# The second half of a chunk's tokens runs four slots behind the first; small loads on SyncE, four weight splits on GpSimd

## What was changed

The job table moves: `wo` 1 from slot 5 to 9, `xa` 1 from slot 8 to 14 (right before `up` 4), `up` 4 to 7 and `down` 2 and 3 later accordingly, `down` 3 into slot 6 of the chunk after the next. The statistics and the normalisation of the second half follow (slots 10 and 11 instead of 7), and so do SyncE's reload and store of that half. In the last chunk `down` 2 and 3 go between the last transposes and values. Ten small loads move from ScalarE's queue to SyncE's, and the low parts of the weights wq1, wo, wq2 and wq3 are made by GpSimd instead of VectorE.

```diff
 JOBS = {
-    0: [(OLD, ("up", 7)), (NOW, rope("q", 1, 1))],
-    1: [(OLD, ("down", 2)), (NOW, rope("q", 1, 2))],
-    2: [(OLD, ("down", 3)), (NOW, rope("q", 1, 3))],
+    0: [(OLD, ("up", 6)), (NOW, rope("q", 1, 1))],
+    1: [(OLD, ("up", 7)), (NOW, rope("q", 1, 2))],
+    2: [(NOW, rope("q", 1, 3)), (OLD, ("down", 2))],
     3: [(NOW, rope("q", 2, 0)), (NOW, rope("k", 2))],
     4: [(LAST, ("ot", 0)), (LAST, ("ot", 1)), (NOW, rope("q", 2, 1))],
-    5: [(LAST, ("wo", 0)), (LAST, ("wo", 1)), (NOW, rope("q", 2, 2))],
-    6: [(NOW, rope("q", 2, 3))],
+    5: [(NOW, rope("q", 2, 2)), (LAST, ("wo", 0))],
+    6: [(NOW, rope("q", 2, 3)), (OLD, ("down", 3))],
     7: [(NOW, rope("q", 3, 0)), (NOW, rope("k", 3))],
-    8: [(NOW, rope("q", 3, 1)), (LAST, ("xa", 0)), (LAST, ("xa", 1))],
-    9: [(LAST, ("up", 0)), (LAST, ("up", 1)), (NOW, rope("q", 3, 2))],
-    10: [(LAST, ("up", 2)), (LAST, ("up", 3)), (NOW, rope("q", 3, 3)), (NEXT, ("xn", 0))],
-    11: [(NEXT, ("xn", 1)), (LAST, ("down", 0)), (NEXT, rope("k", 0))],
-    12: [(LAST, ("down", 1)), (NEXT, rope("q", 0, 0)), (NEXT, rope("q", 0, 1))],
-    13: [(LAST, ("up", 4)), (NEXT, rope("q", 0, 2)), (NEXT, ("vt", 0))],
-    14: [(LAST, ("up", 5)), (LAST, ("up", 6)), (NEXT, rope("q", 0, 3)), (NEXT, ("vw", 0))],
+    8: [(NOW, rope("q", 3, 1)), (LAST, ("xa", 0))],
+    9: [(NOW, rope("q", 3, 2)), (LAST, ("wo", 1)), (LAST, ("up", 0))],
+    10: [(LAST, ("up", 1)), (NOW, rope("q", 3, 3)), (NEXT, ("xn", 0))],
+    11: [(NEXT, ("xn", 1)), (LAST, ("up", 2)), (LAST, ("up", 3)), (NEXT, rope("k", 0))],
+    12: [(LAST, ("down", 0)), (NEXT, rope("q", 0, 0)), (NEXT, rope("q", 0, 1))],
+    13: [(LAST, ("down", 1)), (NEXT, rope("q", 0, 2)), (NEXT, ("vt", 0))],
+    14: [(LAST, ("xa", 1)), (LAST, ("up", 4)), (LAST, ("up", 5)), (NEXT, rope("q", 0, 3)), (NEXT, ("vw", 0))],
     15: [(NEXT, rope("k", 1)), (NEXT, rope("q", 1, 0))],
 }
-LAST_OF_FINAL = {11: [("down", 0)], 12: [("down", 1), ("up", 4)], 13: [("up", 5), ("up", 6), ("up", 7)],
-                 14: [("down", 2), ("down", 3)]}
+LAST_OF_FINAL = {11: [("up", 2), ("up", 3)], 12: [("down", 0)], 13: [("down", 1), ("xa", 1)],
+                 14: [("up", 4), ("up", 5)], 15: [("up", 6), ("up", 7)]}
...
-        low_at = {0: ("wk",), 2: ("wq0",), 4: ("wv",), 8: ("wq1",)}
+        low_at = {0: ("wk",), 2: ("wq0",), 4: ("wv",)}
+        low_at_pool = {8: ("wq1",)}
...
             # SyncE, setup_loads
                 load_tables(1)
+                small_loads()          # the ten loads, before on ScalarE's queue ahead of its first work
                 load_wq(2)
                 load_x(0, True)
...
             # TensorE, after the last chunk's slots
             transposes(NC - 1, SLOTS - 2, FINAL)
             values(NC - 1, SLOTS - 3, FINAL, 1, NC // 2 - 1)
+            job(NC, epilogue[0])       # down 2
             transposes(NC - 1, SLOTS - 1, FINAL)
             values(NC - 1, SLOTS - 2, FINAL, 1, NC // 2 - 1)
+            job(NC, epilogue[1])       # down 3
             values(NC - 1, SLOTS - 1, FINAL, 1, NC // 2 - 1)
-            for plan in epilogue:
+            for plan in epilogue[2:]:
                 job(NC, plan)
...
             # ScalarE
-                    if n == 7 and body != FIRST:
-                        normalise_x1(c, 0)
-                        normalise_x1(c, 1)
+                    if n in (7, 11) and body != FIRST:
+                        normalise_x1(c, n // 11)
-            small_loads()
...
             # GpSimd
+            def split_weight(name):
+                pool.wait_ge(w_hi, WSEQ.index(name) + 1)
+                for src, parts in weight(name):
+                    e = G.tensor_tensor(parts[1], src, parts[0], ALU.subtract)
+                e.then_inc(w_lo_late, 1)
```

More of the change, by code:

```diff
@@ L94 @@
 PROLOGUE = [job for n in range(SLOTS) for job in JOBS[n] if job[0] == NEXT]
-EPILOGUE = [(LAST, (kind, n)) for kind, n in [("ot", 0), ("ot", 1), ("wo", 0), ("wo", 1), ("xa", 0)]
+EPILOGUE = [(OLD, ("down", 2)), (OLD, ("down", 3))] + [(LAST, (kind, n)) for kind, n in [("ot", 0), ("ot", 1), ("wo", 0), ("wo", 1), ("xa", 0)]
             + [("up", n) for n in range(4)] + [("xa", 1), ("down", 0), ("down", 1)]
@@ L253, in build @@
         w_lo = sem("weights_low")
+        w_lo_late = sem("later_weights_low")
         fill_step = sem("fill_steps")
@@ L262, in build @@
         out_v = out.rearrange("b (c f t p) d -> (b c) f p t d", p=P, f=2, t=2)
-        high_at = {0: ("wk", "wq0"), 4: ("wv",), 8: ("wq1",)}
-        low_at = {0: ("wk",), 2: ("wq0",), 4: ("wv",), 8: ("wq1",)}
+        BY_POOL = WSEQ[3:]
+        high_at = {0: ("wk", "wq0"), 4: ("wv",), 6: ("wq1",)}
+        low_at = {0: ("wk",), 2: ("wq0",), 4: ("wv",)}
+        low_at_pool = {8: ("wq1",)}
         after_slot = {0: "wo", 1: "wq2", 2: "wq3"}
@@ L274, in count, with low_done @@
             return c * per + (label * per + n + 1)
+        def low_done(name):
+            return (w_lo_late, BY_POOL.index(name) + 1) if name in BY_POOL else (w_lo, WSEQ.index(name) + 1)
         def sets(c, n):
@@ L391, in load_wq @@
                 if g >= 2:
-                    sp.wait_ge(w_lo, WSEQ.index(f"wq{g - 2}") + 1)
+                    sp.wait_ge(*low_done(f"wq{g - 2}"))
                 sp.dma_start(wq_st[:, g % 2, :, :],
@@ L402, in store, with small_loads @@
                 sp.dma_start(at, yo[:, 2 * f:2 * f + 2, :]).then_inc(stored[f], 16)
+            def small_loads():
+                for r in range(REP):
+                    sp.dma_start(wo_st[(r // 2) * 64:(r // 2 + 1) * 64, r % 2, :],
+                        wo.rearrange("(g r d) n -> r g d n", r=REP, d=DV)[r]).then_inc(ld_w["wo"], 16)
+                sp.dma_start(bup[:, :], b_up.rearrange("(k p) -> p k", p=P), allow_slow_non_contiguous=True
+                    ).then_inc(ld_w["small"], 16)
+                sp.dma_start(bdn[:, :], b_down.rearrange("(a n) -> a n", a=1).broadcast_to([P, D])).then_inc(ld_w["small"], 16)
+                sp.dma_start(scu, up_scale.rearrange("(k p) n -> p k n", p=P)).then_inc(ld_w["small"], 16)
+                sp.dma_start(scd, down_scale.rearrange("(k p) n -> p k n", p=P)).then_inc(ld_w["small"], 16)
+                sp.dma_start(upa_st, up_a.rearrange("(k p) n -> p k n", p=P)).then_inc(ld_w["small"], 16)
+                sp.dma_start(dna_st, down_a.rearrange("(k p) n -> p k n", p=P)).then_inc(ld_w["small"], 16)
             def setup_loads():
@@ L421, in setup_loads_late @@
             def setup_loads_late():
-                sp.wait_ge(w_lo, len(WSEQ))
+                sp.wait_ge(*low_done(WSEQ[-1]))
                 for h in range(2):
@@ L455, in body_of @@
                     setup_loads_late()
[L456 to L459, removed]
                 if half == 0:
@@ L464, in body_of @@
                     keep_keys(c, 1)
+                if body == FIRST:
+                    setup_loads_last(0)
+                else:
+                    reload_x(c, 1, body)
+                    if body != SECOND:
+                        store(c - 1, 1)
                 key_pairs(c, 3, half)
                 if body == FIRST:
-                    setup_loads_last(0)
                     setup_loads_last(1)
@@ L470, in body_of @@
                     keep_keys(c, 2)
-                if body != FIRST:
-                    store(c, 0)
                 if not (isinstance(c, int) and c >= NC - 2):
@@ L476, in body_of @@
                     key_pairs(c + 1, 0, 1 - half)
+                if body != FIRST:
+                    store(c, 0)
+                if body != FINAL:
                     first_values(c + 1, 1 - half)
                 else:
-                    store(c, 1)
+                    reload_x(NC, 0)
                     move_heads(c, 0)
                     move_heads(c, 1)
+                    reload_x(NC, 1)
+                    store(c, 1)
             setup_loads()
@@ L487, in _ @@
             over_chunks(sp, body_of)
-            reload_x(NC, 0)
-            reload_x(NC, 1)
             store(NC, 0)
@@ L585, in job @@
                         name = "wk" if tile[0] == "k" else f"wq{tile[1]}"
-                        pe.wait_ge(w_lo, WSEQ.index(name) + 1)
+                        pe.wait_ge(*low_done(name))
                     if tile[0] == "k":
@@ L600, in job @@
                     if isinstance(c, int) and c < 0:
-                        pe.wait_ge(w_lo, WSEQ.index("wv") + 1)
+                        pe.wait_ge(*low_done("wv"))
                     mm = three_passes(to[0:NG * DV, :], [([t[:, k, :] for t in wv_hl], [t[:, k, :] for t in xt_hl])
@@ L757, in _ @@
         def _(act):
[L758 to L769, removed]
             def exp(c, n):
@@ L886, in _ @@
             prob_high(NC - 1, SLOTS - 1)
-            for plan in epilogue:
+            normalise_y(NC, OLD, 1)
+            for plan in epilogue[2:]:
                 kind, n = plan[0][1]
@@ L1096, in body_of @@
                     flush(c)
-                    if n == 7 and body != FIRST:
```

(25 more changed lines are left out.)

## The program it belongs to

```python
# layernorm has no learned scale; attention: 16 heads of queries, 4 of keys and values,
# query/key size 128, value size 16, rotary positions, window of 64 keys plus the first 32 keys
x = x + layernorm(attention(layernorm(x), wq, wk, wv) @ wo)
# network: 256 -> 1024 -> 256, 4-bit weights with scales per 64, rank-16 additions, biases
w_up = dequant4bit(w_up_q, w_up_scale).T
y1 = x1 @ w_up + b_up + x1 @ w_up_lora_a @ w_up_lora_b      # x1 = layernorm(x)
y2 = relu(y1) @ w_down + b_down + relu(y1) @ w_down_lora_a @ w_down_lora_b
x = x + layernorm(y2)
```

## Where the time went without the edit

| | |
|---|---|
| median of 3 runs | 857.41 us (856.49 to 857.64) |
| the profiled execution | 856.92 us, its span 855.1 us |
| TensorE busy (products) | 745.7 us, 87% of the span |
| VectorE busy | 605.3 us, 71% |
| ScalarE busy | 552.2 us, 65% |
| GpSimd busy | 466.5 us, 55% |
| chain that ended last | 50% TensorE, 19% ScalarE, 16% VectorE, 9% issue, 3% GpSimd |

### One profiled run, no edit

How to read it: one execution, slowest core, us unless ns; L and a number is a source line. 1 busy time by engine, 2 the same in 40 slices (tenths; PEclk the granted TensorE clock), 3 DMA queues, 4 the chain that set the end, 5 groups by cost and what they waited for, 6 DMA issues and landing times.

```text
span 855.1 us, 17865 instructions
## 1 busy us (share of the span) xinstructions
PE 745.7 (87%) x5922; PEld 656.8 (77%) x5922; DVE 605.3 (71%) x1291; ACT 552.2 (65%) x1274; POOL 466.5 (55%) x443
## 2 busy tenths in 40 slices
PE   0878798899998999799898999799998999799466
PEld 0657677698886988698786988688887988689466
DVE  3678568776787678876697678876787676874444
ACT  2567567686668586686667676686768586674232
POOL 0546324774567565774468565775567564773121
PEclk9979999999999999999999999999999999999669
DMA  6341212101330023101241023100341013100100
GB/s 188 99 106 21 70 39 62 34 15 31 67 88 16 10 52 75 32 15 40 41 101 16 16 50 71 38 15 16 67 104 18 6 25 73 36 14 14 49 2 25
DMA packets 133805, 39.63 MB, mean 46 GB/s; under 512 B 117424, under 2 KB 131648, under 8 KB 133712
## 3 DMA queue, kind: packets, MB, share of 16 engines
q1 hardware_dynamic: 129632, 37.93, 19.8%
q10 hardware_dynamic: 4080, 0.51, 0.4%
HBM read 15.11 MB, written 4.19 MB: 23 GB/s over the span
## 4 chain that ended last, share of the span: by engine, by line
PE 50%; ACT 19%; DVE 16%; issue 9%; POOL 3%; ACTq 2%; DMA 0%; DVEq 0%; POOLq 0%; SPq 0%
PE ring L572 36%; PE ps_s L535 6%; ACT turned L802 5%; ACT prob L776 4%; ACT turned L801 3%; ACT scratch L843 3%; PE ps_t L545 3%; DVE qrot L1023 3%; DVE nmax L905 3%; DVE xa L970 2%; DVE st L950 1%; DVE p_l L909 1%; ACT p_h L783 1%; DVE xt_l L1043 1%; PE ps_v L561 1%
## 5 line engine op out<-in xcount | busy, mean ns | idle before, releaser
L1163 POOL TENSOR_TENSOR turned<-turned,cs 128x512 f32<-128x512 f32 x160 | 205.3, 1291 | 173.3 <-ACT turned L802 173.2
L776 ACT ACTIVATE prob<-ps_s,nmax 128x128 f32<-128x128 f32 x512 | 145.8, 369 | 89.6 <-DVE nmax L905 89.6
L801 ACT ACTIVATE turned<-ring 64x512 f32<-64x512 f32 x160 | 95.0, 594 | 86.4 <-PE ring L572 82.8
L1023 DVE TENSOR_TENSOR qrot<-ring,cs 128x512 f32<-128x512 f32 x128 | 88.2, 689 | 79.7 <-ACT turned L802 79.6
L535 PE MATMUL ps_s<-kall,qrot 128*128 128x128 f32 x1024 | 143.2, 283 | 0.0
L535 PEld LDWEIGHTS ps_s<-kall,qrot 128*128 128x128 f32 x1024 | 127.2, 194 | 0.4
L572 PE MATMUL ring<-xt_h,wq_h 128*128 128x512 f32 x256 | 108.9, 425 | 5.3 <-DVE qrot L1023 3.5
L1188 POOL TENSOR_TENSOR rstd<-vareps,minus_half 128x2 f32<-128x2 f32 (+1 forms) x56 | 42.1, 751 | 120.5 <-DVE vareps L960 120.3
L1168 POOL TENSOR_TENSOR x_l<-scratch,x_h 128x512 fp32r<-128x512 f32 x56 | 71.8, 1282 | 59.8 <-DVE x_h L1055 59.8
L572 PE MATMUL ring<-xt_l,wq_h 128*128 128x512 f32 x256 | 103.5, 404 | 0.0
L572 PE MATMUL ring<-xt_h,wq_l 128*128 128x512 f32 x256 | 102.7, 401 | 0.0
(11 more groups left out here) (113 smaller groups left out, 1738.5 us busy)
## 6 DMA issues: line engine op xcount, KB each, us to landing
kall<-kall SPq DMA_DIRECT2D x160, 64.0 KB, 2.3
vwin<-vnat SPq DMA_DIRECT2D x144, 38.2 KB, 2.0
xa<-in_L_attn_x SPq DMA_DIRECT2D x8, 512.0 KB, 4.3
scratch<-in_L_attn_x SPq DMA_DIRECT2D x16, 256.0 KB, 2.8
out<-scratch SPq DMA_DIRECT2D x16, 256.0 KB, 2.1
scratch<-in_L_attn_wq SPq DMA_DIRECT2D x4, 512.0 KB, 5.9
oall<-oall SPq DMA_DIRECT2D x14, 128.0 KB, 2.4
cs<-in_tables SPq DMA_DIRECT2D x2, 512.0 KB, 9.0
```

The costliest lines, as they stand in the source:

```text
L776: e = nc.scalar.activation(prob[:, n % 2, k, :], ps_s[n % 2][:, k, :], ACT.Exp, bias=nmax[:, n % 2, k:k + 1])
L801: nc.scalar.activation(turned[0:64, n % 2, :], ps[64:128, :], ACT.Copy)
L1023: V.tensor_tensor(rotated(n), in_blocks(tile, ring[bank][:, :]), in_blocks(tile, cs[:, (half + label) % 2, 0, :]), ALU.mult).then_inc(take ...
L1163: G.tensor_tensor(turned[:, n % 2, :], turned[:, n % 2, :], cs[:, (half + label) % 2, 1, :], ALU.mult).then_inc(sin_done, 1)
```

## Measured

The edit cost 5.9% of the run time.

The changed kernel takes 907.46 us (904.95 to 909.4, 4 runs) where the kernel before takes 857.1 us: 1.0586 times as long, 95% interval 1.0559 to 1.0613. The profiled execution spans 903.2 us against 855.1 us, 48.1 us more. TensorE is busy 767.7 us instead of 745.7 with the same 5922 products, at a mean granted clock of 0.939 instead of 0.962; the other 26.1 us are idle time of TensorE (135.5 us against 109.4).

A forecast was written before the change was run, and what follows sets the result against it. The prediction took TensorE as the bound from 80 us on, so only its idle time could be won: 857.4 - 6 (start) - 7 (loop) - 2 (end), about 842 us; it predicted 843 us, range 832 to 853.

The forecast's parts named there:

- 7 us in the loop: Loop: spreading the halves, less a longer wait at the second half's transposes, wins a net 1 us a chunk, 7 us.
- The start, counted at 6 us: Before the first projection: issues on SyncE let it begin near 14 us; 6 of 7 us won, GpSimd's slower splits counted.
- The wait at the second half's transposes: Loop, before the second half's first network product: wait grows from 0.9 us on average to about 2 in each of seven chunks.
- The route named for a slower end: Loop: uncovered low-part wait grows to 4 us a chunk, nothing thinned out; 28 us lost against 8 won, 877 us; slower 0.07.
- Four slots between the halves should thin this out: Loop: setting the two close halves four slots apart should ease the waits during their norms; part of the net 7 us.
- the stretch in which the chain leaves TensorE: Loop: with both halves close together, the chain of waits leaves TensorE while their norms run; no separate size given.
- The end, counted at 2 us: Last chunk: two last-network products fill gaps of the last softmax, TensorE idle 5.19 of 20 us, slightly delaying last values; 2 us.

## Afterwards

### Why the prediction was wrong

**What was forecast:** 843 us (832 to 853), by 6 us won at the start, 7 us in the loop and 2 us at the end. Measured were 907.5 us against 857.1: the start was right, the loop was wrong in sign, 57 us lost where 7 were to be won.

**The main cause** is the place of two jobs of the second half in the engines' fixed orders, so that TensorE waits twice more in most chunks, and behind almost every one of these waits its clock falls to half for a while. (1) The second half's transposes stand right before the network product that needs them: TensorE waits 3.23 us a chunk. With these transposes one slot earlier, behind the down projection, the changed kernel took 878.0 us instead of 907.5. (2) The second half's statistics stand on VectorE ahead of slot 11's maxima and push the maxima, the exponentials and the copies of the next chunk's input back; its first key projection waits up to 4.26 us a chunk (0.17 in a chunk before). With the statistics one slot later the changed kernel took 884.3 us. With both moves it took 856.7: 50.8 of the 58.5 us that the job table costs. The other 7.7 us were not taken apart; waits for the first half's normalised rows (18.7 us in all with both moves, 6.2 of it in the epilogue; before, 7.5, and 7.3) are still there, and the key projection still waits 1.9 us a chunk.

**The start, counted at 6 us:** right, and a little small. With the setup part alone (small loads on SyncE, four splits on GpSimd) the kernel took 849.0 us, 8.1 less. The prediction said that the first projection could begin near 14 us; it began at 13.13, before at 21.38. The Trainium skill, on the page "DMA: Bandwidth & Descriptors", section "Issuing engines are not separate DMA queues", says that transfers share the same DMA engines whoever issues them, so that spreading the issuing saves only the sequencer's time. The traces agree: what was won is ScalarE's time, 15 us of issuing ahead of its first work. GpSimd's splits took something back, as counted: TensorE waited 3.42 us for the low part of wq1, where it had waited 1.87 us for VectorE's.

**The wait at the second half's transposes, counted at "about 2 us in each of seven chunks":** the mechanism was right, the size was not. The prediction took 0.9 us as the length of this wait before, but the 16 waits of that line stand ahead of `wo` 0 and `up` 0; ahead of `up` 4 TensorE did not wait for low parts at all. The wait was 3.23 us, because ScalarE's copy stands behind the slot's exponentials (1.14 us) and a normalisation of the network's output (about 1 us), and each wait has a second price that the sum left out: products behind it run at half the clock. In a run with the setup part and this one job moved, 3.78 us of waiting made a chunk 6.7 us longer and the kernel 45.6 us slower, of which TensorE's busy time took 26.4 us (768.3 against 741.9). The route named for a slower end, an uncovered wait of 4 us a chunk and 877 us, had the right place, but went by the wait's length alone, and knew only one of the two places.

**"Four slots between the halves should thin this out":** this is the step that failed: 57 us lost in the loop where it was to win 7 net. The changed table did take away some waits, about 11 us of short ones ahead of the first half's output projection and first network product. But each piece that moved landed ahead of something that TensorE needs soon, the statistics ahead of the maxima and the transposes ahead of their own product, and these two places cost 50.8 us. The wait for the first half's normalised rows grew too, from 0.2 us in the loop to 16.7.

The prediction took the stretch in which the chain leaves TensorE as crowding, which spreading would ease. ScalarE was waiting there rather than crowded: a norm goes from VectorE to GpSimd to ScalarE, and ScalarE stands still for the result. Before, the second half's norm was made while ScalarE waited for the first half's: in one chunk it waited 2.19 us for the first and not at all for the second. Apart, each half has a wait of its own: 3.23 us and 2.16 us in a chunk of the changed kernel. Waits of ScalarE in the changed kernel for the norm's last factor:

```profile
ACT scratch L855 <- POOL nmr L1201: 59.7, 19, 7.1
```

Before, this line had 36.7 us in 12 waits: seven more waits, one for each of seven chunks, and 23 us, about 7 of them because the first half's waits grew from 2.19 us. But this is not what cost the 50.8 us: with both moves made the line still has 62.0 us in 19 waits, and the kernel takes 856.7 us. What these waits cost by themselves no run shows.

A third suspect was the last down projection. Moved to slot 6, it does delay the first half's norm; but with it put into slot 3 the kernel took 905.4 us, only 2.0 less, because it had been covering ScalarE's wait for the first half's norm, and TensorE now waited 26.4 us for the low parts of the probabilities instead of 6.8. With both bad places mended a chunk takes 97.5 us, against 96.2 before: the distance of four slots bought no time, all in all, in any run here.

**The end, counted at 2 us:** not seen. The stretch in which the two products now stand, from the seventh output transposes to the eighth, takes 79.1 us, before 78.6, and from there to the end the kernel takes 50.95 us, before 51.25. No run tried this move alone. The two products in the gaps stand on the chain: the second, 2.94 us long, ends right before the last values.

### What to carry to other kernels

When a table moves jobs between slots, go through each engine's order at the new place and ask two things: what stands right behind the job that needs its result, and what the other engines must now finish first. A producer and its consumer should not stand side by side in TensorE's order where other engines work between them, and a long statistic should stand behind, not ahead of, the small operation that feeds TensorE. Price a wait of TensorE with the slow products that may stand behind it, and read from the granted clock whether they do; here that made 3.78 us cost 6.7.

### What the runs showed of the hardware that was not expected

A wait of 3.78 us was followed by products at a granted clock of 0.50 for about 5 us, from 514.07 us on. In the changed kernel the wait of 3.23 us was followed by products at full pace first, and the fall came 1.3 us after work had begun again. Windows of TensorE, first behind a wait of 4.26 us, then around that of 3.23 us:

```profile
503.00:507.00 4.00, 3.06 (x7) 0.50 0.00 0
...
525.00:529.00 4.00, 0.77 (x7) 1.00 0.00 0
529.00:533.00 4.00, 4.00 (x23) 0.59 0.19 66
```

So TensorE reads 100% busy in the window from 529 to 533 us and is granted 0.59 of its clock: a "busy" TensorE has to be read beside the granted clock. Behind each of the eleven waits of 3.19 to 4.26 us in the loop of the changed kernel the clock fell. Shorter waits do not show by their length whether it will. In the changed kernel TensorE waits 2.70 us, until 271.00 us, and again 2.70 us, until 373.50 us: the first wait is followed by a granted clock of 0.50, the second by 1.00. With both moves made, the windows from 479 to 491 us, around a wait of 1.86 us, all have 1.00, but behind a wait of 1.85 us that ends at 185.18 us it is 0.57. Windows of TensorE, two of the changed kernel, then one with both moves made:

```profile
271.00:275.00 4.00, 4.00 (x23) 0.50 0.35 121
...
374.00:378.00 4.00, 4.00 (x38) 1.00 0.12 42
...
185.00:189.00 4.00, 3.82 (x14) 0.57 0.00 0
```
